# Layer-1 attention's first weights, first context and first norm moved beside the layer-0 feed-forward

### Which function is being tuned?

```python
def bitlinear(x, W, b):                      # layer-0 feed-forward, twice, with a gelu between
    w_scale = clip(mean(abs(W)), EPS)
    Wq = clip(round(W / w_scale), -1, 1) * w_scale
    x_scale = clip(max(abs(x), axis=-1), EPS)
    xq = clip(round(x * (127 / x_scale)), -128, 127) * (x_scale / 127)
    return einsum('bnd,hd->bnh', xq, Wq) + b

def L1_xattn(x, memories, ...):              # 16 heads of 64
    xn = layernorm(x) * ln_g + ln_b
    q, k, v = heads(xn @ Wq), heads(xn @ Wk), heads(xn @ Wv)
    mem = heads(memories @ Wm)
    k, v = concat([k, mem]), concat([v, mem])
    return softmax(q @ k.T * 64 ** -0.5) @ v @ Wo + bo

x = x + L0_ffn(layernorm(x))
x = x + L1_xattn(layernorm(x), ctx_1024)     # called with an x that is normalized once more inside
```

### What does the change do?

The attention's weights, first context, gain, shift and biases get their places and semaphores before the feed-forward begins, and four things run beside it: the loads; the split of weight piece 0, 1, 2, 3 in the rounds of batch 2, 3, 4, 5 (ACT copies the high part at the end of its round, DVE subtracts at the end of its own); the split of the first context in the round of batch 6; and both norms of batch 0 in the rounds of batches 6 and 7. x1, xn, xnT, attT, mem and other take the places of feed-forward buffers. The two stages become one, with a plain barrier between them; the semaphores of both are cleared, each group with a barrier, at the end of the attention.

```diff
+def stage_l01(nc, sh, d):
     with ExitStack() as ctx:
         ff = layer0_ffn(nc, sh, ctx)
         l0_attention(nc, sh, d, ff)
-        l0_ffn(nc, sh, d, ff)
+        la = layer1_attention(nc, sh, ctx, ff)
+        l0_ffn(nc, sh, d, ff, la)
+        l1_attention(nc, sh, d, la)
+
+def layer1_attention(nc, sh, ctx, ff):
...
+    la.x1, la.xn = ff.xr, ff.xn
+    la.xnT = ff.w[:].rearrange("p k (c s) -> p (k c s)", c=KD).rearrange("p (c s) -> p c s", c=KD)
+    la.attT = ff.wq[:].rearrange("p k f -> p (k f)").bitcast(F32).rearrange("p (a m s) -> p a m s", a=2, m=HALF_M)
+    la.mem = ff.b1[:].rearrange("p (t e) -> p t e", t=TPB)
+    la.other = ff.b2
...
+def attention_high_weights(act, la, j):
+    act.wait_ge(la.w_loaded[j % 2], 16 * (j // 2) + 16)
+    act.activation(attention_columns(la, 0, j), la.w_stage[:, j % 2].rearrange("p n c s -> p (n c) s"), ACT.Copy).then_inc(la.w_high, 1)
...
+def attention_norm_middle(dve, sh, la, b):
+    attention_norm(dve, sh, la, b, 0)
+    dve.wait_ge(la.xn_ready, 2 * b + 1)
+    attention_statistics(dve, sh, la, b, 1)
...
+        SPLIT_AT = {2: 0, 3: 1, 4: 2, 5: 3}
         block = ctx.enter_context(nc.Block())
+
+        @block.sync
+        def _(sp):
+            attention_load_weights(sp, la, d, 0)
+            attention_load_weights(sp, la, d, 1)
+            for dst, name in [(la.gain, "L1_g"), (la.shift, "L1_b"), (la.bo, "L1_bo")]:
+                sp.dma_start(dst[:], d[name]).then_inc(la.s_loaded, 16)
+            attention_load_context(sp, la, d, 0)
+            sp.dma_start(la.wo[:], d["L1_wo"]).then_inc(la.s_loaded, 16)
+            for j in range(2, HALF_M):
+                attention_load_weights(sp, la, d, j)
 
         @block.gpsimd
...
                 if b + 2 < B:
                     ffn_take_in(pool, sh, ff, b + 2)
                     add_bias(b + 2)
+                else:
+                    layernorm_pool(pool, sh, la.stats_ready, la.rstd_ready, b + 2 - B)
+                if b == B - 2:
+                    attention_low_context(pool, la, 0)
 
         @block.vector
...
                 if b + 2 < B:
                     ffn_quantize_x(dve, sh, ff, b + 2)
+                if b in SPLIT_AT:
+                    attention_low_weights(dve, la, SPLIT_AT[b])
+                if b == B - 2:
+                    attention_statistics(dve, sh, la, 0, 0)
+                    dve.wait_ge(ff.xq_ready, B * TPB)
+                    attention_norm_middle(dve, sh, la, 0)
+                if b == B - 1:
+                    attention_norm(dve, sh, la, 0, 1)
             add_out(B - 1)
...
                     ffn_integers(act, ff, b + 2, xr, xq, ff.xr_ready, ff.xq_ready)
                     keep_xqT(b + 2)
+                if b in SPLIT_AT:
+                    attention_high_weights(act, la, SPLIT_AT[b])
+                if b == B - 2:
+                    act.wait_ge(la.ctx_loaded, 16)
+                    act.activation(la.ctx_split[:, 0], la.ctxT[:], ACT.Copy).then_inc(la.ctx_high, 1)
...
+    nc.all_engine_barrier()
...
-            rstd(0, 0)
-            low_weights(0)
-            rstd(0, 1)
-            low_weights(1)
-            low_context(0)
+            rstd(1, 0)
             low_tokens(0)
-            rstd(1, 0)
-            low_weights(2)
             rstd(1, 1)
-            low_weights(3)
             keep_mem(0)
...
-            norm_statistics(0, 0)
-            norm_middle(0)
-            norm_apply(0, 1)
-            norm_statistics(1, 0)
-            norm_middle(1)
+            attention_statistics(dve, sh, la, 1, 0)
+            attention_norm_middle(dve, sh, la, 1)
...
-            high_weights(0)
-            high_weights(1)
-            high_context(0)
-            act.wait_ge(s_loaded, 16 * len(SMALL))
+            act.wait_ge(s_loaded, 4 * 16)
             for b in range(2):
                 act.wait_ge(first_turned, b + 1)
                 for c in range(KD):
                     keep_turned(b, c, bank[4 + b][:, c * S:(c + 1) * S])
                 if b == 0:
                     high_tokens(0)
-                    for m in range(2, MR):
-                        high_weights(m)
                     for n in range(6):
                         high_job(n)
...
-STAGES = [stage_l0, stage_l1_attention, stage_l12, stage_l3]
+STAGES = [stage_l01, stage_l12, stage_l3]
```

More of the change, by code:

```diff
@@ L26 @@
 M1 = INNER1 // P
+HALF_M = M1 // 2
 F0, F1 = 1024, 1024
@@ L268, in ffn_integers @@
         act.activation(q[:, t], rounded[:, t], ACT.Identity, bias=ff.unround[:, 0:1]).then_inc(ready, 1)
-def stage_l0(nc, sh, d):
+def stage_l01(nc, sh, d):
     with ExitStack() as ctx:
@@ L274, in stage_l0, with sb @@
         l0_attention(nc, sh, d, ff)
-        l0_ffn(nc, sh, d, ff)
+        la = layer1_attention(nc, sh, ctx, ff)
+        l0_ffn(nc, sh, d, ff, la)
+        l1_attention(nc, sh, d, la)
+def layer1_attention(nc, sh, ctx, ff):
+    def sb(name, shape, dt=F32):
+        return ctx.enter_context(nc.sbuf_tensor("c_" + name, shape, dt))
+    la = Shared()
+    la.w_stage, la.w_split = sb("w_stage", [P, 2, 4, KD, P]), sb("w_split", [P, 2, 4, KD, HALF_M * P], F32R)
+    la.wo, la.gain, la.shift, la.bo = sb("wo", [P, 2 * HALF_M, D]), sb("gain", [P, KD]), sb("shift", [P, KD]), sb("bo", [P, D])
+    la.ctxT, la.ctx_split = sb("ctxT", [P, KD, S]), sb("ctx_split", [P, 2, KD, S], F32R)
+    la.x1, la.xn = ff.xr, ff.xn
[3 more added lines that the diff above has]
+    la.other = ff.b2
+    (la.s_loaded, la.w_high, la.w_ready, la.ctx_loaded, la.ctx_high, la.ctx_ready, la.stats, la.stats_ready, la.rstd_ready,
+     la.xn_ready, *la.w_loaded) = semaphores(
+        nc, ctx, "c", "s_loaded w_high w_ready ctx_loaded ctx_high ctx_ready stats stats_ready rstd_ready xn_ready "
+        "w_loaded0 w_loaded1")
+    return la
@@ new lines, in attention_load_weights, with attention_load_context, attention_columns @@
+def attention_load_weights(sp, la, d, j):
+    if j >= 2:
+        sp.wait_ge(la.w_ready, j - 1)
+    sp.dma_start(la.w_stage[:, j % 2], d["L1_w"][:, j]).then_inc(la.w_loaded[j % 2], 16)
+def attention_load_context(sp, la, d, r):
+    if r:
+        sp.wait_ge(la.ctx_ready, r)
+    at = r % B * KD
+    sp.dma_start(la.ctxT[:], d["ctxT"][:, at:at + KD, :]).then_inc(la.ctx_loaded, 16)
+def attention_columns(la, hl, j):
+    m = j % HALF_M
+    return la.w_split[:, hl, :, :, m * P:(m + 1) * P].rearrange("p n c s -> p (n c) s")
@@ new lines, in attention_high_weights, with attention_low_weights @@
+def attention_high_weights(act, la, j):
+    act.wait_ge(la.w_loaded[j % 2], 16 * (j // 2) + 16)
+    act.activation(attention_columns(la, 0, j), la.w_stage[:, j % 2].rearrange("p n c s -> p (n c) s"), ACT.Copy).then_inc(la.w_high, 1)
+def attention_low_weights(dve, la, j):
+    dve.wait_ge(la.w_high, j + 1)
+    dve.tensor_tensor(attention_columns(la, 1, j), la.w_stage[:, j % 2].rearrange("p n c s -> p (n c) s"),
+                      attention_columns(la, 0, j).bitcast(F32), ALU.subtract).then_inc(la.w_ready, 1)
@@ new lines, in attention_low_context, with attention_statistics, attention_norm @@
+def attention_low_context(pool, la, r):
+    pool.wait_ge(la.ctx_high, r + 1)
+    pool.tensor_tensor(la.ctx_split[:, 1], la.ctxT[:], la.ctx_split[:, 0].bitcast(F32), ALU.subtract).then_inc(la.ctx_ready, 1)
+def attention_statistics(dve, sh, la, b, n):
+    layernorm_statistics(dve, sh, (lambda t: la.x1[:, t]) if n else (lambda t: x_tile(sh, b * TPB + t)), la.stats, la.stats_ready, b,
+                         per=2, k=n)
+def attention_norm(dve, sh, la, b, n):
+    layernorm_apply(dve, sh, (lambda t: la.x1[:, t]) if n else (lambda t: x_tile(sh, b * TPB + t)), la.xn if n else la.x1,
+                    la.rstd_ready, la.xn_ready, b, per=2, k=n)
@@ L705, in _, with l0_ffn @@
             job(len(jobs) - 1)
-def l0_ffn(nc, sh, d, ff):
+def l0_ffn(nc, sh, d, ff, la):
     with ExitStack() as ctx:
@@ L851, in _, with l1_attention @@
                     take_in(b + 2)
-def stage_l1_attention(nc, sh, d):
+    nc.all_engine_barrier()
+def l1_attention(nc, sh, d, la):
     with ExitStack() as ctx:
@@ L869, in stage_l1_attention @@
         NB = 3
[L870 to L876, removed]
+        w_split, wo, gain, shift, bo = la.w_split, la.wo, la.gain, la.shift, la.bo
+        ctxT, ctx_split, x_split = la.ctxT, la.ctx_split, sb("x_split", [P, 2, 2, KD, S], F32R)
+        xn, xnT, mem, other, attT = la.xn, la.xnT, la.mem, la.other, la.attT
         q, k = sb("q", [P, 2, MR, S], F32R), sb("k", [P, 2, MR, SK], F32R)
-        v, mem = sb("v", [P, 2, KC, HR, P], F32R), sb("mem", [P, TPB, HR * DH1])
+        v = sb("v", [P, 2, KC, HR, P], F32R)
         probs = sb("probs", [P, NB, 2, SK])
@@ L881, in stage_l1_attention @@
         negmax, sums, rsums = sb("negmax", [P, 4, 2]), sb("sums", [P, 4, 2]), sb("rsums", [P, 4, 2])
[L882 to L885, removed]
+        s_loaded, w_ready, ctx_loaded, ctx_high, ctx_ready = la.s_loaded, la.w_ready, la.ctx_loaded, la.ctx_high, la.ctx_ready
+        xn_ready = la.xn_ready
```

(43 more changed lines are left out.)

### Where does the old version spend its time?

How to read it: one execution, slowest core, us unless ns; L and a number is a source line. 1 busy time by engine, 2 the same in 40 slices (tenths; PEclk the granted TensorE clock), 3 DMA queues, 4 the chain that set the end, 5 groups by cost and what they waited for, 6 DMA issues and landing times. The chain is left out here.

```text
span 2352.7 us, 37315 instructions
## 1 busy us (share of the span) xinstructions
PE 2034.8 (86%) x12733; PEld 1713.4 (73%) x12740; DVE 1495.6 (64%) x3461; ACT 1127.8 (48%) x2473; POOL 885.0 (38%) x709
## 2 busy tenths in 40 slices
PE   5889967569999899999879998968999995995995
PEld 5788854357777677777659787767999994874784
DVE  6988877557888877777637114754444445564565
ACT  4777746446767667777620553322333331121442
POOL 5666534344454444544400000005224524220762
PEclk9999989889999999999979999979999997887998
DMA  5010000110000000000027001112122314311324
GB/s 191 15 62 15 6 1 1 53 35 9 6 6 10 23 5 10 6 6 5 1 80 249 22 0 64 53 39 82 67 79 95 135 34 112 133 45 38 104 86 146
DMA packets 52572, 125.28 MB, mean 53 GB/s; under 512 B 13028, under 2 KB 28525, under 8 KB 49078
## 3 DMA queue, kind: packets, MB, share of 16 engines
q1 hardware_dynamic: 35222, 95.02, 11.8%
q0 software_dynamic: 6816, 18.62, 2.5%
q10 hardware_dynamic: 10368, 9.44, 1.3%
HBM read 99.59 MB, written 23.48 MB: 52 GB/s over the span
## 5 line engine op out<-in xcount | busy, mean ns | idle before, releaser
L1001 POOL TENSOR_TENSOR c_probs<-c_probs,c_rsums 128x1024 f32<-128x1024 f32 x128 | 242.3, 1894 | 260.6 <-DVE c_rsums L1087 260.6
L1091 DVE TENSOR_TENSOR c_probsT<-bank,c_probsT 128x1024 fp32r<-128x1024 f32 x128 | 156.2, 1220 | 138.7 <-ACT c_probsT L1207 138.5
L1202 ACT ACTIVATE c_probs<-bank,c_negmax 128x512 f32<-128x512 f32 x256 | 174.4, 684 | 45.0 <-DVE c_negmax L1083 44.3
L118 POOL TENSOR_TENSOR rstd<-var,minus_half 128x2 f32<-128x2 f32 (+1 forms) x40 | 32.4, 810 | 424.7 <-DVE var L106 424.1
L1207 ACT ACTIVATE c_probsT<-bank 128x1024 fp32r<-128x1024 f32 x128 | 131.3, 1026 | 84.1 <-PE bank L1341 84.1
L408 POOL TENSOR_TENSOR a_probs<-a_probs,a_rsums 128x1024 f32<-128x1024 f32 x64 | 121.7, 1902 | 119.7 <-DVE a_rsums L479 119.7
L1083 DVE TENSOR_REDUCE c_negmax<-bank 128x2 f32<-128x1024 f32 x128 | 156.1, 1220 | 3.0 <-PE bank L1332 1.1
L1356 PE MATMUL bank<-c_probsT,c_v 128*128 128x256 f32 x1024 | 142.3, 293 | 9.7 <-DVE c_probsT L1091 3.8
L1341 PE MATMUL bank<-ident,c_probs 128*128 128x128 f32 x1024 | 137.2, 278 | 15.2 <-POOL c_probs L1001 8.0
L1356 PEld LDWEIGHTS bank<-c_probsT,c_v 128*128 128x128 f32 x1024 | 130.4, 195 | 20.4 <-issue 11.9
L1341 PEld LDWEIGHTS bank<-ident,c_probs 128*128 128x128 f32 x1024 | 114.6, 142 | 32.7 <-issue 20.2
(11 more groups left out here) (507 smaller groups left out, 6045.2 us busy)
## 6 DMA issues: line engine op xcount, KB each, us to landing
f_w_stage<-in_L_w SPq DMA_DIRECT2D x9, 2176.0 KB, 8.2
d_pieces<-in_L_tw SPq DMA_DIRECT2D x32, 512.0 KB, 4.8
h_w_stage<-in_L_w SPq DMA_DIRECT2D x8, 1024.0 KB, 6.3
x_sorted<-zero SPq DMA_DIRECT2D x1, 4864.0 KB, 21.1
y_sorted<-f_y ACTq DMA_DIRECT2D x38, 128.0 KB, 1.7
f_xs<-x_sorted ACTq DMA_DIRECT2D x34, 128.0 KB, 2.0
c_w_stage<-in_L_w SPq DMA_DIRECT2D x8, 512.0 KB, 4.2
c_ctxT<-in_ctxT SPq DMA_DIRECT2D x16, 256.0 KB, 2.8
```

The source lines that it names most:

```text
L1001: pool.tensor_tensor(probs[:, U % NB], probs[:, U % NB], rsums[:, U % 4].unsqueeze(2).to_broadcast([P, 2, SK]), ALU.mult)\
L1091: dve.tensor_tensor(probsT[:, :, 1, U % TPB], turned_p, probsT[:, :, 0, U % TPB].bitcast(F32), ALU.subtract)\
L1202: act.activation(probs[:, U % NB, par], s_p[U % 2][:, par], ACT.Exp, bias=negmax[:, U % 4, par:par + 1], accum_out=sums[:, U % 4, par:par ...
```

### How long did it take before?

| | |
|---|---|
| median of 3 runs | 2351.98 us (2351.94 to 2353.64) |
| profiled execution | 2354.38 us, span 2352.7 us |
| busy share of the span | PE 86%, PEld 73%, DVE 64%, ACT 48%, POOL 38% |
| 456 to 474 us: busy us | PE 1.88, DVE 8.72, ACT 5.22, POOL 8.03; granted clock 0.59 |
| 474 to 493 us: busy us | PE 12.59, DVE 10.57, ACT 5.54, POOL 9.04; granted clock 0.72 |
| 386 to 411 us: busy us | PE 18.59, DVE 18.77, ACT 15.74, POOL 9.34; granted clock 0.93 |

### Faster or slower?

About level: a run takes 0.48% more time than it did.

The change made the kernel slower: 2360.32 us median of 9 runs (2356.16 to 2364.69) against 2351.94 us of the kernel before in the same comparison (9 runs, 2340.35 to 2356.78), a ratio of 1.0048 with a 95% interval of 1.0033 to 1.0063. The forecast was 2342 us.

A forecast was written before the change was run, and what follows sets the result against it. The prediction took a start-up chain at the attention's opening to bound the kernel: 15.5 us saved there, less 5.5 us for ACT's copies and the barriers, gives 10 us saved, 2342 us, between 2337 and 2347.5.

The forecast's parts named there:

- The gain: Attention's opening: first product 11.4 us sooner, the 3.39 us weight-split wait gone, 0.7 us for TensorE's clock; together 15.5 us saved.
- The two further barriers at the end of the attention: End of the attention: two more barriers with clearing, at most 1.12 us each, counted as 1.3 us lost.
- DVE's subtractions, the context and the norms fall into waits: Feed-forward: this added work fits into existing waits, so no cost was counted for it.
- The four copies on ACT's path: Feed-forward, between ACT's copies of turned input and integers: four high-weight copies of 1.056 us cost 4.2 us.
- The way named as strongest for a slower kernel: Feed-forward: each loaded round loses 5 us instead of 1, DVE waiting for ACT, lower clock; 20 us lost, about 2358 us.

### Why was the prediction wrong?

The forecast was 2342 us, 15.5 us won in the attention's opening and 5.5 us lost; the measured time was 2360.32 us, 8.4 us above before by the medians and 11.3 us by the ratio (0.0048 of 2351.94).

**The gain was right.** The prediction took it that with the first norm, the context and the splits ready at the barrier, PE could start at once, which it put at 15.5 us. The stretch from the first statistics behind the barrier to the first scores of the attention fell from 34.13 to 16.46 us, by 17.7 us (17.0 in a second pair of profiles). PE turned the first batch as the barrier opened, and the wait for the last weight split was gone. The two further barriers at the end of the attention, put at 1.3 us, lengthened the gap between its last sum and the next stage from 1.79 to 2.35 us, by 0.56.

**The step that failed is "DVE's subtractions, the context and the norms fall into waits", put at nothing.** For the subtractions that is untrue, and this is the main cause of the slowdown: the feed-forward grew from 93.5 to 127.6 us, by 34.1. Of that, 32.9 us lie in the four rounds (one batch's turn each) in which a weight piece is split, 8.2 us a round, and the second pair of profiles shows the same 32.9. DVE was idle at that place, but what stood next in its program was the scale search over a gelu that had already ended. The subtraction put in front of it waits for an ACT copy that comes at the very end of ACT's round, behind PE's bias matmuls and the copy of the turned input. So the search, which used to run ahead of the bias matmuls, and rounding and clamp, which used to run beside them, had to follow them, and ACT stood idle for 6.57 us in each of four rounds before the integers. The run that shows it outright put only the waits back: with the subtractions behind the next scale search the kernel took 2338.71 us, and with four bare waits added in the old place, and no work, 2361.14 us. Moving only ACT's copies into ACT's idle time, with DVE's program as it was, gave 2339.62 us. For the context and the norms the step nearly holds: with both the subtractions and ACT's copies moved, the round that has them took 10.54 us instead of 9.63.

The prediction shows no row of DVE for this step. DVE does wait at the end of its round, but for the gelu, and the gelu comes ahead of the new copy in ACT's program: what DVE waited for before the change is ready long before what it waits for after it. The Trainium skill, "PSUM — Partial Sum Buffer", section "Engine vs sequencer instructions", says that the queues of ScalarE, VectorE and GpSimdE are strictly first in, first out. The traces agree: with the bare waits, DVE stood idle for 12.33 us in front of a scale search whose input was done, at a wait that was not the search's own.

**The four copies on ACT's path were about right.** The place was read rightly, between two copies that follow each other without a gap, and the term was 4.2 us, their own length. With the subtractions out of the way and the copies left where they were, each of the four rounds took 0.95 us more than the 13.0 us of a round without them, 3.8 us together; with the copies moved into idle time too, that was gone. The kernel as a whole came from 2338.71 to 2329.17 us, 9.5 us, but not all of that is the copies' length: 3.2 us are a higher granted clock in two rounds, one of them ahead of any copy, and 1.2 us lie in the round of batch 6, where the last subtraction no longer held up the scale search. Whether the copies had kept the clock down in the other of the two rounds is not shown; if they had, they cost 5.4 us and not 3.8.

**The way named as strongest for a slower kernel was the one that happened.** It put DVE waiting for ACT at 5 us a round and the kernel at about 2358 us; a slower kernel had a chance of 0.04. The loss was about 8 us a round, and the prediction follows neither program through one round to weigh it. That 2358 us came so near to the measured time is luck: the feed-forward lost 34.1 us and not 20, the opening won 17.7 and not 15.5, and stages that the change does not touch were shorter in the profiles of after.

**The sum.** The touched stretches give 34.1 less 17.7 plus 0.56, a loss of 17.0 us; the times give 8.4 to 11.3. The difference lies in stages whose program did not change, but for the places of some buffers: from the first scores to the end two profiles of after took 1851.3 and 1854.6 us, two of before 1859.8 and 1861.3. Over all eight profiles that part reached from 1849.0 to 1861.6 us, so most of this may be spread; whether the change has any part in it stays open.

### What carries over to other kernels?

Idle time on an engine is no place to put work until two orders are known: what the engine's next instruction waits for, and where the producer of the new work's input stands in its own engine's program. Work moved into such a gap may wait only for things that are done before the gap ends; otherwise put the producer into idle time of its own and the consumer behind the instruction that the loop needs. Here that moved eight instructions by a few lines each and turned a loss of 0.5% into a gain of 0.9%.

### What did the runs show of the hardware?

Waiting also cost TensorE its clock. In the feed-forward the granted clock fell from 0.89 (366 to 458 us, before) to 0.78 (360 to 486 us, after). The four bare waits alone took it from 0.88 (with the subtractions moved, 402.21 to 444.08 us, three rounds in which a weight piece is split) to 0.75 (the waits put back, the same three rounds, 412.81 to 474.97 us). How much of the lost time is the clock's own was not separated. After 6.77 us without a matmul the 16 transposes of h's integers took 2.16 us at a granted clock of 0.50, where the same 16 took 1.06 us at 1.00 right behind other matmuls: the levels of 1.2 and 2.4 GHz. The two rows of after, one round apart:

```profile
386.94 1.06 PE L943 MATMUL bank<-ident,b_hq 128*128 128x128 bf16 x16
...
406.89 2.16 PE L943 MATMUL bank<-ident,b_hq 128*128 128x128 bf16 x16 [6.77 <-ACT b_hq L269]
```

The clock also differs between rounds of one and the same program. Two neighbouring rounds of the feed-forward before, from one copy of the integers to the next (columns: stretch, its length, busy us of PE, PEld, DVE, ACT and POOL, granted clock, DMA share, GB/s):

```profile
389.74:402.76 13.02, 9.81 (x51) 5.65 (x52) 10.02 (x24) 7.87 (x13) 5.20 (x6) 0.87 0.00 0
402.76:414.10 11.34, 8.13 (x51) 4.88 (x52) 8.20 (x21) 7.88 (x13) 4.99 (x6) 1.00 0.01 2
```

The 1.68 us between them is all PE's (9.81 and 8.13 us busy). Two profiles of the kernel before had two and one of the short rounds among the first six, so that two profiles of some rounds differ by 1.7 us for each short round that one has and the other has not.

DVE and POOL slowed each other. The weights' subtraction took 1.23 us alone and 2.06 us beside POOL's clamp, and two clamps took 2.48 us alone and 3.34 us beside it. The Trainium skill, "SBUF — State Buffer", section "SBUF: two separate sides", says that a VectorE instruction with two SBUF inputs and a GpSimd instruction that reads SBUF hold a shared port in turn, each for its whole length, while the other stands still. For the subtraction the sum agrees: 411.80 and 2.06 is 413.86 us, and the first of two clamps from 411.41, at 1.24 us, with 1.23 us of subtraction behind it, ends at 413.88 (an estimate from the times alone). For the two clamps it agrees less well: 2.48 and 1.23 us would be 3.71, measured are 3.34. With the subtractions and ACT's copies both moved the subtraction took 2.06 us too, and the four rounds with a weight piece took 50.4 us, as before the change.
